# A graph layer with experts: rows handed on tile by tile, the sort dealt out over blocks, the first one-hots on VectorE

## What was changed

The start hands on rows tile by tile: ScalarE normalises, TensorE turns tile t and projects tile t-1. The edges are loaded in another order, in two parts by partitions, and the first chunk's fields are cut first. Placing is cut into groups (`place_group`), and each half piece of the next chunk's sort is put behind a fixed block of the 25. ScalarE's three-step one-hots of chunk 0 (`first_hot`) are dropped; VectorE makes them with `hot_block`, as for the other chunks. In the last chunk `choose` compares logits instead of probabilities, `queue` of the last group but one comes after that of the last block, the first expert's w1 is rounded sooner, and `turn_rows` waits for one landed tile at a time.

```diff
+FIRST_SLOT = (0, UN) + (0,) * (SC - 2)
+HALF_SLOTS = (None, (10, 11, 12, 13, 14, 15, 16, 17, 18, 19)) + ((5, 6, 7, 9, 10, 11, 13, 14, 16, 17),) * (SC - 2)
+START_HALVES = (16, 17, 19, 20, 22, 23, 24, 25)
+TABLE_SLOT = (None, NB - UN) + (NB - UN - 1,) * (SC - 2)
...
+            def normalize(t):
+                g, u = t // UN, t % UN
+                act.wait_ge(S["ln_ready"], g + 1)
+                act.wait_ge(S["tp_ready"], t + 1)
+                act.activation(xn[:, u, :], acc[:, t, :], ACT.Identity, bias=shift[:, t, :],
+                               scale=rstd[:, t, :]).then_inc(S["xn_ready"], 1)
...
+            for t in range(NB + 1):
+                if t < NB:
+                    turned_out(t)
+                if t > 0:
+                    projected_out(t - 1)
+                if t % UN == 2 and t // UN + 1 < NG:
+                    group_root(t // UN + 1)
+                if t + 2 < NB:
+                    normalize(t + 2)
...
-            def first_hot(g, us):
-                for u in us:
-                    at = TAB[0] + g * (UN * POP[0]) + u * POP[0]
-                    for j in range(POP[0]):
-                        act.activation(apart[:, j, :], iota_node[:, :], ACT.Abs,
-                                       bias=t_src[:, bass.ds(at + j, 1)], scale=-1.0)
...
-            project(0)
-            base(0)
-            project(1)
-            project(2)
-            open_sort()
-            sort_chunk_piece(0, 0)
-            project(3)
-            sort_chunk_piece(0, 1)
-            project(4)
-            for g in range(2, NG):
-                sort_chunk_piece(0, g)
+            for t in range(NB + 1):
+                if t < NB:
+                    turn_row(t)
+                if t > 0:
+                    project(t - 1)
+                if t == UN + 1:
+                    base(0)
+                if t == START_HALVES[0]:
+                    open_sort()
+                if t in START_HALVES:
+                    sort_half(0, START_HALVES.index(t))
+            for h in range(len(START_HALVES), 2 * NG):
+                sort_half(0, h)
...
-                sum_group(s, 0, range(0, 2))
-                base(s + 1)
-                sum_group(s, 0, range(2, UN))
-                top(s + 1)
-                pe.wait_ge(S["table_ready"], s + 1)
-                open_sort(s + 1)
-                sort_chunk_piece(s + 1, 0)
-                with pe.Fori(1, NG - 1) as g:
-                    sum_group(s, g)
-                    sort_chunk_piece(s + 1, g)
-                sort_chunk_piece(s + 1, NG - 1)
-                close_sort(S)
-                sum_group(s, NG - 1, last=True)
+            for s in range(SC - 1):
+                for t in range(NB):
+                    sum_group(s, t // UN, (t % UN,), last=(t // UN == NG - 1))
+                    sort_step(s + 1, t)
...
             def turn_rows(e, s):
-                pe.wait_ge(s_xs[s], 32 * (e - s) + 64)
                 pe.wait_ge(S["xn_split"], 2 * e + 2)
-                for k in range(KD):
-                    for t in range(NT):
+                for t in range(NT):
+                    pe.wait_ge(s_xs[s][t], 8 * (e - s) + 16)
+                    for k in range(KD):
...
+            def sort_step(s, t):
+
+                first = FIRST_SLOT[s]
+                if s == 1 and t < UN:
+                    count_group(1, t, blk_const, run_const)
...
+                if t == first:
+                    place_group(s, 0)
+                    place_group(s, 1)
...
+                if t in HALF_SLOTS[s]:
+                    build_half(s, HALF_SLOTS[s].index(t))
...
+                if t >= NB - UN and s < SC - 1:
+                    count_group(s + 1, t - (NB - UN), blk_const, run_const)
...
+                add_block(S, g + s * NG, g, u)
+                if g == NG - 1:
+                    hot_block(s + 1, 0, u)
+                else:
+                    hot_block(s, g + 1, u)
...
+                dve.tensor_tensor(smv(3), LG[d], wide(MAXL), ALU.is_equal)
+                dve.drain()
+                dve.tensor_tensor(smv(3), smv(3), rev_last[:, :, :] if g == NG - 1 else rev5, ALU.mult)
...
-                    if u == 3 and g > 0:
+                    if u == 3 and 0 < g < NG - 1:
                         queue(g - 1, (g - 1) % 2)
+            queue(NG - 2, (NG - 2) % 2)
             choose(NG - 1, 0)
             queue(NG - 1, 0)
```

More of the change, by code:

```diff
@@ L34 @@
 EP = 125
+EVEN_P = EP - EP % 16
 EC = N_EDGES // EP
@@ L279, in graph_moe @@
         s_x = [sem(f"x_in{g}") for g in range(NG)]
-        s_xs = [sem(f"xs_in{i}") for i in range(2)]
+        s_xs = [[sem(f"xs_in{i}_{t}") for t in range(NT)] for i in range(2)]
         s_rows = [sem(f"rows_stored{i}") for i in range(2)]
@@ L427, in _, with weight_parts @@
             pool.sem_inc(S["const"], 1)
[L429 to L437, removed]
-            pool.memset(b2_both[:, :], 0.0).then_inc(S["b2_clear"], 1)
+            pool.memset(b2_both[:, :], 0.0).then_inc(S["b2_clear"], 1)
+            pool.iota(rev[:, :], pattern=[[-1, N_EXP]], base=N_EXP, channel_multiplier=0,
+                      allow_small_or_imprecise_dtypes=True)
+            pool.iota(token_i[:, 0, :], pattern=[[P, NB]], base=1, channel_multiplier=1)
+            pool.iota(token1[:, :], pattern=[[P, NB]], base=1, channel_multiplier=1,
+                      allow_small_or_imprecise_dtypes=True)
+            pool.memset(fills[:, :], 0.0)
+            pool.memset(hot_sum[:, :], 0.0)
+            def weight_parts(c0, c1):
+                of = rec[:, PAD + c0:PAD + c1, :]
+                pool.tensor_copy(of[:, :, 3], e_w[:, c0:c1])
+                pool.drain()
+                pool.tensor_tensor(w_rest[:, c0:c1], e_w[:, c0:c1], of[:, :, 3], ALU.subtract)
+                pool.drain()
+                pool.tensor_copy(of[:, :, 4], w_rest[:, c0:c1])
+                pool.drain()
+                pool.tensor_tensor(of[:, :, 5], w_rest[:, c0:c1], of[:, :, 4], ALU.subtract
+                                   ).then_inc(S["wparts_ready"], 1)
+            pool.wait_ge(S["w_edges_in"], 32)
+            weight_parts(0, WIDE[0])
+            weight_parts(WIDE[0], EC)
             def gathers(Q, n, pop, tail=None):
@@ L523, in _, with group_root @@
[L523 to L531, removed]
+            def group_root(g):
+                root(g, moments[:, g * UN:(g + 1) * UN, :], rstd[:, g * UN:(g + 1) * UN, :])
@@ new lines, in fields, with turned_out, projected_out @@
+            def fields(c0, c1):
+                act.wait_ge(S["bits_ready"], 2)
+                for i in range(3):
+                    last = act.activation(rec[:, PAD + c0:PAD + c1, i], e_bits[:, i + 1, c0:c1], ACT.Copy)
+                last.then_inc(S["parts_ready"], 1)
+            def turned_out(t):
+                act.wait_ge(S["tp_ready"], UN + t + 1)
+                act.activation(xT[:, t, :], b(TP[t % len(TP)])[:, 0:D], ACT.Copy).then_inc(S["xt_ready"], 1)
+            def projected_out(t):
+                act.wait_ge(S["hp_ready"], UN + t + 1)
+                act.activation(h_sb[:, t, :], b(HL[t % len(HL)])[:, 0:D], ACT.Copy).then_inc(S["h_evac"], 1)
@@ L642, in round_w1 @@
                                ).then_inc(S["w1_hi"], 1)
+            for g in range(NG):
+                for u in range(UN):
+                    step(g, u)
+                    if g == NG - 1 and u == 2:
+                        round_w1(0)
+            turned(NG - 1, UN - 1)
+            exponent(NG - 1)
             def round_w2(e, s, again=True):
@@ L662, in row_index @@
                 if again:
-                    act.wait_ge(s_xs[s], 32 * (e - s))
+                    for t in range(NT):
+                        act.wait_ge(s_xs[s][t], 8 * (e - s))
                 act.activation(row_from[:, s, :], seat_from[:, bass.ds(e, 1), :], ACT.Copy
@@ L732, in _, with turn_row, project @@
             pe.wait_ge(S["w_in"], 16 * KD)
[L735 to L739, removed]
-                    for k in range(KD):
[L741 to L750, removed]
+            def turn_row(t):
+                pe.wait_ge(S["xn_ready"], t + 1)
+                if t >= len(TP):
+                    pe.wait_ge(S["xt_ready"], UN + t - len(TP) + 1)
+                for k in range(KD):
+                    last = pe.transpose(b(TP[t % len(TP)])[:, k * P:(k + 1) * P], xn[:, t % UN, k * P:(k + 1) * P],
+                                        ident[:, :])
+                last.then_inc(S["tp_ready"], 1)
+            def project(t):
+                pe.wait_ge(S["xt_ready"], UN + t + 1)
+                if t >= len(HL):
+                    pe.wait_ge(S["h_evac"], UN + t - len(HL) + 1)
+                for k in range(KD):
+                    last = pe.matmul(b(HL[t % len(HL)])[:, 0:D], lhsT=xT[:, t, k * P:(k + 1) * P],
+                                     rhs=wlr[:, k, 0:D], start=(k == 0), stop=(k == KD - 1))
+                last.then_inc(S["hp_ready"], 1)
             def base(s):
```

(180 more changed lines are left out.)

223 lines of the change are left out of this document (92 added, 131 removed).

## The program it belongs to

```python
def _L0_gnn_ref(x, edge_row, edge_col, edge_val, weight_l, bias_l, weight_r, bias_r):
    h = x @ weight_l
    msgs = edge_val[:, None] * h[edge_col]
    agg = jax.ops.segment_sum(msgs, edge_row, num_segments=N)
    out = agg + bias_l
    return out + x @ weight_r + bias_r

def _L0_ffn_ref(h, gate_w, gate_b, w1, b1, w2, b2):
    ...
    probs = jax.nn.softmax(x @ gate_w + gate_b, axis=-1)
    idx = jnp.argmax(probs, axis=-1)
    # pos: place of a token in its expert's queue; at most C = ceil(1.25 T / E) tokens are kept
    buf = jnp.zeros((E, C, D)).at[idx, pos_safe].set(x, mode='drop')
    hmid = jax.nn.relu(jnp.einsum('ecd,edf->ecf', buf, w1) + b1[:, None, :])
    ybuf = jnp.einsum('ecf,efd->ecd', hmid, w2) + b2[:, None, :]
    y_tok = ybuf[idx, pos_g] * (prb * kept)[:, None]
    ...

x = x + _L0_gnn_ref(_layernorm(x), src, dst, edge_weight, ...)
x = x + _L0_ffn_ref(_layernorm(x)[None], ...)[0]
```

## Baseline

| | |
|---|---|
| time, median of 3 | 896.25 us (893.73 to 898.17) |
| the profiled execution, its time and its span | 894.94 us, 893.2 us |
| PE, DVE, ACT, POOL busy | 686.1, 660.5, 274.0, 519.9 us |
| first gather of h rows begins | 80.37 us |
| last gather of h rows begins | 649.8 us |
| first turn of the first expert's rows begins | 684.20 us |
| VectorE busy from 90 to 180 us | 25.60 + 23.16 + 26.70 us |

### Its profile

The page is one execution under the profiler, slowest core; times in us unless marked ns, Lnnn a source line. Parts: engine busy times, 40 slices in busy tenths (PEclk is TensorE's granted clock), DMA queues, the critical chain, the costliest instruction groups (busy, mean ns, idle before and its releaser), DMA issues.

```text
span 893.2 us, 15266 instructions
## 1 busy us (share of the span) xinstructions
PE 686.1 (77%) x4538; PEld 575.5 (64%) x4538; DVE 660.5 (74%) x1718; ACT 274.0 (31%) x677; POOL 519.9 (58%) x537
## 2 busy tenths in 40 slices
PE   0796788679676877779778787687763999999992
PEld 0574567467555755557556565566652999999992
DVE  5977967998789868978898875576754577666642
ACT  3444575100010001000100001232331667777750
POOL 5003565777777777777777777777714044444422
PEclk9998699889988998789979997787875999999997
DMA  6112222333333333333333336555523444545500
GB/s 197 59 61 66 83 89 82 101 105 102 106 106 101 106 104 101 103 100 106 107 104 104 106 106 197 165 165 161 160 83 103 134 122 117 126 123 125 108 10 9
DMA packets 52043, 96.28 MB, mean 108 GB/s; under 512 B 10312, under 2 KB 34840, under 8 KB 51992
## 3 DMA queue, kind: packets, MB, share of 16 engines
q0 software_dynamic: 27136, 64.67, 26.9%
q1 hardware_dynamic: 24568, 30.71, 10.8%
q10 hardware_dynamic: 288, 0.26, 0.1%
HBM read 83.06 MB, written 13.76 MB: 108 GB/s over the span
## 4 chain that ended last, share of the span: by engine, by line
PE 47%; DVE 29%; issue 10%; DMA 4%; POOL 4%; DVEq 4%; ACT 1%; ACTq 0%; POOLq 0%; SPq 0%
PE bank L805 13%; PE ps_sort L782 7%; PE bank L938 7%; PE bank L939 7%; PE bank L940 7%; DVE late L1065 6%; DVE early L1092 4%; DVE late L298 3%; POOL landed L443 3%; DMA landed<-h_rows,idx 2%; DVE rank L1049 2%; DVE nodes L1111 2%; DVE steps L1019 2%; PE bank L748 2%; DVE steps L1030 1%
## 5 line engine op out<-in xcount | busy, mean ns | idle before, releaser
L443 POOL DMA_INDIRECT landed<-h_rows,idx x440 | 421.9, 959 | 209.7 <-issue 116.8
L805 PE MATMUL bank<-landed,early 128*128 128x256 f32 x880 | 254.4, 441 | 83.3 <-issue 40.5
L805 PEld LDWEIGHTS bank<-landed,early 128*128 128x128 f32 x880 | 183.1, 218 | 135.7 <-issue 75.2
L544 ACT ACTIVATE idx<-t_dst 128x3 uint32 (+4 forms) x150 | 30.2, 203 | 425.8 <-PE bank L805 425.7
L782 PE MATMUL ps_sort<-late 125*128 125x150 bf16 x1650 | 126.3, 238 | 24.2 <-DVE late L1065 23.9
L782 PEld LDWEIGHTS ps_sort<-late 125*128 125x128 bf16 x1650 | 119.0, 103 | 34.1 <-DVE late L298 27.4
L1065 DVE TENSOR_SCALAR late<-iota_rank,rank 125x512 bf16<-125x512 f16 (+1 forms) x425 | 125.7, 364 | 0.0
L1111 DVE TENSOR_TENSOR nodes<-nodes,bank 128x256 f32<-128x256 f32 (+1 forms) x150 | 61.4, 413 | 73.3 <-PE bank L805 72.5
L1092 DVE TENSOR_SCALAR early<-iota_node,t_src,t_w 128x128 f32<-128x128 f32 x400 | 115.3, 360 | 0.0
L467 POOL DMA_INDIRECT landed<-norm_rows,row_from x32 | 34.0, 1064 | 113.9 <-ACT row_from L664 74.5
L298 DVE TENSOR_TENSOR late<-steps,bank 125x1200 bf16 (+3 forms) x50 | 65.9, 1318 | 17.8 <-PE ps_sort L782 17.0
(11 more groups left out here) (203 smaller groups left out, 1068.8 us busy)
## 6 DMA issues: line engine op xcount, KB each, us to landing
late<-in_L_ffn_w_dram SPq DMA_DIRECT2D x16, 1024.0 KB, 5.3
landed<-h_rows,idx POOLq DMA_INDIRECT x440
h_rows<-early SPq DMA_DIRECT2D x5, 640.0 KB, 3.4
norm_rows<-early SPq DMA_DIRECT2D x5, 640.0 KB, 3.5
nodes<-in_x_dram SPq DMA_DIRECT2D x4, 640.0 KB, 11.8
out_dram<-nodes SPq DMA_DIRECT2D x4, 640.0 KB
nodes<-in_x_dram SPq DMA_DIRECT2D x1, 512.0 KB
out_dram<-nodes SPq DMA_DIRECT2D x1, 512.0 KB
```

Of the source, the lines that this page charges most:

```text
L443: pool.indirect_dma_start(fetched[:, u * NJ + j, :], None, h_rows, bass.IndirectOffsetOnAxis(ap=idx[:, u, j:j + 1], axis=0)).then_inc(Q["f ...
L805: last = pe.matmul(b(AG[u])[:, 0:D], lhsT=hot[:, u * NJ + j, :], rhs=fetched[:, u * NJ + j, :], start=(j == 0 and own is None), stop=(j == ...
```

## Timing with the edit

Change in run time: -1.3%.

| | before | after |
|---|---|---|
| time, median | 897.0 us (893.73 to 898.17, 4 runs) | 884.08 us (883.47 to 887.33, 4 runs) |
| ratio, with 95% interval | | 0.9869 [0.9832, 0.9906] |
| the profiled execution: time, span | 894.94, 893.2 us | 883.47, 881.7 us |
| TensorE's first turn of a row block begins | 22.99 us | 9.33 us |
| first gather of h rows begins | 80.4 us | 66.0 us |

The changed kernel is faster, by 1.3% of the time. The two spans differ by 893.2 - 881.7 = 11.5 us, and the stages add up to that: 14.4 us won at the start, 7.7 us lost while GpSimd gathers, 4.7 us won behind it, 0.2 us in the experts. The 346th gather is the fourth of the last chunk; counted to that chunk's first gather, the 343rd, chunks 1 to 4 take 371.6 and 378.6 us, so the difference is the same within 0.1 us.

A forecast was written before the change was run, and what follows sets the result against it. The prediction took GpSimd's gathers, one at a time, to set the pace between the first chunk's sort and the experts. From 896 us it took 7 (start), 3 (chunk 0) and 6 (tail), giving 880 us, range 867 to 893 us.

The forecast's parts named there:

- 7 at the start: Before the first gather: passing rows tile by tile brings it from 80.37 us to near 73 us, 7 us sooner.
- 3 in the gathers: In chunk 0: GpSimd's wait for indices, about 13 us beyond its usual pace, shrinks; 3 us won.
- 6 in the tail: Behind the gathers: later queueing, fewer choosing operations and row turns not waiting for all four landings; together 6 us.
- VectorE's own remaining chain: At the start: with 25 normalisations taken off VectorE, its remaining chain sets the stage; first gather near 73 us.
- GpSimd's pace: Between the first chunk's sort and the experts: 440 gathers, 1.265 us each, 557 us in all, set the pace.
- the better spread fills its idle time: In chunk 0: VectorE, busy some 80%, has its idle time filled, but the new one-hots use it up; 3 us won.
- The estimate of 14 us of added work: In chunk 0: VectorE also gets the 50 one-hots, 0.29 us each, 14 us.
- where the forecast had no change: Chunks 1 to 4: dealing the next sort out over 25 blocks shortens them hardly at all, as gaps hide behind GpSimd.
- queueing and choosing: In the tail: queueing of the last group but one, 3.4 us, leaves the path; choosing loses some five operations, 1.2 us.
- the size expected: In the tail: first row turns no longer wait for all four landings, where 1.97 us of turning follow the last.
- The strongest way to the other side: One-hots bind chunk 0, costing 14 us, and slow hand-over leaves the start no gain: 904 us; slower by over 0.5%: 0.08.

## Review

### Why the prediction came out near the time, with two of its terms off

The forecast was 880 us, as 896 less 7 at the start, 3 in the gathers and 6 in the tail. The kernel took 884.08 us, and 881.33 us in later runs. The sum is near by luck, because its errors cancel in part: with the measured terms it is 896 - 14.4 + 7.7 - 4.7 = 884.6 us.

**The main cause is the start, and its term was too small.** The kernel is faster because the first gather comes 14.4 us sooner; the stages behind it lose 2.9 us together. The step was: "VectorE's own remaining chain then sets this stage; I estimate the first gather near 73 us, 7 us sooner." The first gather moved from 80.4 to 66.0 us. The stage doesn't end with VectorE's ranks, though. They are ready only 3.4 us sooner (40.05 to 36.65 us), and behind them the chain runs over TensorE, which still has blocks to project and pieces of the sort to multiply. From the chain of the kernel before:

```profile
40.05 0.20 DVE rank_top L1143
...
62.96 4.32 PE bank L748 x20
```

Before, TensorE waited 23.0 us for the first normalised rows, had projected 10 of the 25 blocks when the ranks were ready, and ended its last projection at 67.3 us; six of the ten half pieces of the first sort then stood behind it, and the first gather came 13.1 us later. After, TensorE begins at 9.33 us, has projected 14 blocks when the ranks are ready and ends the last projection at 59.3 us; only three half pieces stand behind it, and the gather comes 6.7 us later. So of the 14.4 us VectorE's ranks have 3.4, TensorE's projecting behind them 4.6 and the sort behind the last projection 6.4. With turning, projecting and the sort's halves put back to groups of five the first gather came at 75.1 us and the kernel took 891.7 us: the hand-over by tiles, together with the places it makes for the sort's halves, gives 9.1 of the 14.4 us. TensorE's early start alone is at most the other 5.3 us, as it began at 9.5 us in that run too.

**The gathers: the sign was wrong.** That GpSimd's pace would leave chunks 1 to 4 little to win was right in kind, but the step "the better spread fills its idle time, but the new work uses it up: I count 3 us won" failed; no working was given for the 3. (A chunk has 73 or 74 gathers, not the 75 of its working, which changes no term.) From the first to the last gather it takes 577.2 us (575.7 in a second profile) instead of 569.5 (571.4 with the kernel before's loop written out).

In chunk 0 VectorE is busy for 58.6 of 60 us from 90 to 150 us and the blocks wait for it: 76.6 and 77.1 us instead of 75.6. Moving the one-hots is what costs here. With them back on ScalarE, the rest as changed, chunk 0 took 71.25 us and the kernel 875.51 us (874.88 to 880.55). So without the one-hots chunk 0 is 75.6 - 71.25 = 4.4 us shorter than before, near the 3 us that were forecast with them, and the one-hots took 5.4 us (5.9 by the second profile). The estimate of 14 us of added work was right in size (130.0 - 115.3 = 14.7 us more in all), but their price was smaller: without them VectorE waits 8.4 us for TensorE's sums while chunk 0 is gathered, with them 3.1 us.

In chunks 1 to 4, where the forecast had no change, 6.9 us were lost (4.8 in the second profile). The idle times between the gathers there sum to 90 to 93 us in every profile, so the gathers themselves grew: from 283.3 to 292.1 us in all. Eight of them, of 1.8 us or more where the median is 0.95, make up 8.7 us of this growth. The timeline (start, us) shows how, with two such gathers of chunk 0, GpSimd of the changed kernel first:

```profile
122.22 2.04 POOL L464 DMA_INDIRECT landed<-h_rows,idx  x1 [1.22 <-ACT idx L594]
...
126.05 2.46 POOL L464 DMA_INDIRECT landed<-h_rows,idx  x1 [0.54 <-issue]
```

and VectorE at the same time:

```profile
121.52 1.91 DVE L1134 TENSOR_SCALAR late<-iota_rank,rank 125x512 bf16<-125x512 f16 x7
...
125.52 2.17 DVE L1134 TENSOR_SCALAR late<-iota_rank,rank 125x512 bf16<-125x512 f16 x8
```

Both gathers begin inside a run of sort one-hots and end only after it (122.22 + 2.04 = 124.26 us, 121.52 + 1.91 = 123.43 us). Fourteen of the 15 gathers of 1.8 us or more of this profile began inside such a run, and the other 0.2 us ahead of one. With the runs cut in two by the block's sum no gather took over 1.34 us and chunks 1 to 4 took 378.7 us. The loss follows the number of such gathers: with 8 and 6 of them in chunks 1 to 4 the changed kernel took 382.3 and 380.2 us there. With the first one-hots back on ScalarE, the start back in groups and the ranks addressed through registers, the same order of gathers and one-hots had 4, 3 and 2 of them and took 377.9, 377.1 and 376.8 us. The old order took 375.4 us, and 377.4 us with its loop written out. So the 6.9 us are the upper end of what these profiles show, and most of it is the stretching; with the runs cut, the 378.7 us go with many gathers lengthened by less (288.2 us in all, against 283.3 before).

**The tail: right in kind.** Forecast 6 us, measured 37.8 - 33.1 = 4.7 us. From the last gather to the first gather of the expert's rows, queueing and choosing gave 25.1 - 21.8 = 3.3 us instead of 4.6. The queueing of the last group but one did not leave VectorE's chain: it takes 3.3 us there from 653.86 us, now beside TensorE's work on the last block. Behind the first gather of those rows 12.7 - 11.3 = 1.4 us came, the size expected, but only 0.8 us of it lies behind the last landing (3.5 to 2.6 us), where the turning fell from 1.97 to 0.69 us; the other 0.6 us lies between that gather and the last landing and was not forecast. The strongest way to the other side, a start that gains nothing and 14 us lost to the one-hots, didn't come about.

### What to carry to other kernels

Where one engine is taken to set a stage, look at what the others still have to do when it is done: here the largest parts of the gain were TensorE's sort pieces and projections that no longer stood behind VectorE's ranks, 6.4 and 4.6 us, and TensorE's beginning 13.7 us sooner was worth at most 5.3 us of the 14.4 without the hand-over by tiles that kept it at work. Moving work to an engine that a stage already fills costs there, even when the same change frees that engine elsewhere: here the spread with the one-hots left on ScalarE took 875.51 us, less than either kernel. And an instruction stream that sets the pace, as GpSimd's gathers do, should be read for the length of its instructions, not only for its waits.

### What the runs showed of the hardware

A gather and VectorE's sort one-hots can hold each other up, and which of the two gives way isn't fixed. The one-hots of the changed kernel from 182 to 540 us (shortest/median/longest ns):

```profile
L1134 DVE TENSOR_SCALAR late<-iota_rank,rank x289: 332/341/557, 181.7 to 503.6; 125x512 bf16<-125x512 f16 x145
```

Of the 81 gathers that began while a sort one-hot ran, 14 took 1.8 us or more and no one-hot beside them took over 0.4 us; beside 38 others a one-hot was stretched over 0.4 us, and the gather stayed under 1.8 us; beside the remaining 29 neither was. In the kernel before no gather took over 1.33 us, and beside 54 of the 91 that began while a sort one-hot ran a one-hot was stretched. Why the new order makes GpSimd the loser at times stays open. With the ranks addressed through registers 7 stretched gathers remained, and the number varies between two profiles of the same kernel (15 and 9).

The Trainium skill, in the page "SBUF — State Buffer", section "Who interferes with whom", says that VectorE and GpSimd share a pair of memory ports, that in VectorE's modes with two ports whichever operation issues first holds the pair for the whole instruction while the other fully blocks, and that `tensor_scalar` can enter such a mode while `tensor_tensor` has none and contends only with GpSimd's reads, when both its inputs lie in SBUF. The traces agree in that one of the two is stretched in 52 of the 81 cases and that no gather was held past 1.34 us with the block's sum, a tensor_tensor, inside the runs. They differ in that a gather was held for several instructions: it waited through the rest of a run of seven or eight, up to 2.47 us, where one one-hot takes 0.34 us.
